# A one-core metaformer layer: expert steps of 512 and 208 slots, expert-interleaved second tiles, two loads of the last stage placed earlier

### What does this kernel compute?

```python
def _L0_ffn_ref(h, gate_w, gate_b, w1, b1, w2, b2):
    B, L, D = h.shape                     # 1, 9216, 256
    C = max(1, math.ceil(1.25 * T / E))   # 1440
    probs = jax.nn.softmax(x @ gate_w + gate_b, axis=-1)
    idx = jnp.argmax(probs, axis=-1)
    prb = jnp.take_along_axis(probs, idx[:, None], axis=1)[:, 0]
    pos = (jnp.cumsum(one_hot, axis=0) * one_hot).sum(-1).astype(jnp.int32) - 1
    kept = pos < C
    buf = jnp.zeros((E, C, D)).at[idx, pos_safe].set(x, mode='drop')
    hmid = jax.nn.relu(jnp.einsum('ecd,edf->ecf', buf, w1) + b1[:, None, :])   # F = 1024
    ybuf = jnp.einsum('ecf,efd->ecd', hmid, w2) + b2[:, None, :]
    y_tok = ybuf[idx, pos_g] * (prb * kept)[:, None]
    return jnp.nan_to_num(y_tok, nan=0.0, posinf=10000.0, neginf=-10000.0)

t = _to_tokens(x)
t = t + _L0_ffn_ref(_ln_t(t), ...)
x = _from_tokens(t, x)
```

### What does the change do?

Fixed steps have 512 slots, free ones 208, and there are 12 free steps, 28 in all. The stride of an expert's slots is 1,440. The plan's tables are ordered by tile number first and expert second. `SHARED` is (4, 5). As a step now fills a bank, the small bound matmul writes to bank 7, which the turned rows of y also use; it sits at other points of a step, with waits on either side. Chunks 0 and 1 of `token_y` are loaded during the last free steps (in the turn of the ninth of them, s = 24), once the rows of the steps before it have landed. The blank rows of the slot table are all written before the power stage. The other edits reorder the tables of the plan to match.

```diff
 E, FF = 8, 1024
 KF = FF // P
 CAP = 1440
-STRIDE = 1536
+STRIDE = CAP
 SLOTS = E * STRIDE
-STEP = 480
-SP_ = 120
+STEP = 512
+SP_ = 128
 SJ = STEP // SP_
 EXPERT_STEPS = 2
 FIXED = E * EXPERT_STEPS
-REST = 192
-RP = 96
+REST = 208
+RP = 104
 RJ = REST // RP
 OWN = EXPERT_STEPS * STEP
 OWN_TILES = -(-(CAP - OWN) // REST)
 CAND = E * OWN_TILES
-SHARED = (1, 2)
+SHARED = (4, 5)
+SURE = (OWN + REST) // (4 * 128)
 FREE = (HW - E * (OWN + 1)) // REST + E
 STEPS = FIXED + FREE
 UNIT_REC = 18
 ROW = C + E + 1
 NO = C + E
-ROWS = SLOTS + 2 * 128
+ROWS = 12288
 BLANK = 12
 UB = 4
...
-        BOUND_SLOTS = [(0, 4), (0, 7)]
-        UNIT_SLOTS = [(0, 4), (0, 6), (1, 0)]
+        BOUND_SLOTS = [(0, 2), (1, 0)]
+        UNIT_SLOTS = [(0, 2), (0, 4), (1, 0)]
...
-        BLANKS = (SLOTS // P + NT) // BLANK + 1
+        BLANKS = (ROWS // P + NT) // BLANK
+
+        def bounds_of(e):
+
+            return banks[:, 7 if e else 6, 496:504]
...
@@ -486,14 +491,6 @@
                 sp.dma_start(unit_free[:, t, :], unit_kept[bass.ds(e, 1), :, :].rearrange("e p n -> p (e n)")
                              ).then_inc(units_loaded, 16)
             load_free_weights(1)
-            for s in range(FIXED, STEPS - 2):
-                load_rows(s + 2)
-                load_free_weights(s - FIXED + 2)
-
-
-            for b in range(2):
-                sp.wait_ge(y_out[b], written_to(STEPS, b))
-
             def load_y(k, m, over):
                 if past(k, 6):
                     hold(sp, summed, k - 5, held)
@@ -501,7 +498,20 @@
                              token_y[bass.ds(k * CHUNK, CHUNK), :].rearrange("(j p) c -> p j c", p=P)
                              ).then_inc(y_loaded[m], 16)
 
-            unrolled(NCH, 6, [(0, load_y)])
+            for s in range(FIXED, STEPS - 2):
+                load_rows(s + 2)
+                load_free_weights(s - FIXED + 2)
+                if s == FIXED + E:
+                    for b in range(2):
+                        sp.wait_ge(y_out[b], written_to(FIXED + E, b))
+                    for k in range(SURE):
+                        load_y(k, k, None)
+
+
+            for b in range(2):
+                sp.wait_ge(y_out[b], written_to(STEPS, b))
+            for k in range(SURE, NCH):
+                load_y(k, k % 6, None)
             for b in range(3):
                 sp.wait_ge(stored[b], 16 * NCH // 3)
...
             def blank_rows(k, m, over):
@@ -567,7 +577,7 @@
                     blank_slots(k - (NCH - 3))
 
             unrolled(NCH, 2, [(1, x_offset), (1, x_part), (1, blank_rows)])
-            for q in range(3, SLOTS // P // BLANK - 2):
+            for q in range(3, ROWS // P // BLANK):
                 blank_slots(q)
...
-            unrolled(NCH, 2, [(0, power), (0, blank_tokens), (0, last_blanks)])
-            pool.iota(limit[:, :, :], pattern=[[0, E], [REST, OWN_TILES]], base=OWN, channel_multiplier=0,
+            unrolled(NCH, 2, [(0, power), (0, blank_tokens)])
+            pool.iota(limit[:, :, :], pattern=[[REST, OWN_TILES], [0, E]], base=OWN, channel_multiplier=0,
...
             def bound(e, n):
 
                 hold(pe, w_peaks, e * (2 * W_PARTS) + (n + 1) * W_PARTS, held)
-                pe.matmul(banks[:, 6, 496 + 4 * n:500 + 4 * n], ones1[:, :], peaks[:, n, :], start=True, stop=True
+                pe.matmul(bounds_of(e)[:, 4 * n:4 + 4 * n], ones1[:, :], peaks[:, n, :], start=True, stop=True
                           ).then_inc(bounded, 1)
 
...
                     if s >= FIXED and f == 4:
                         down(s, 1)
                     if e < E and (s % EXPERT_STEPS, f) in BOUND_SLOTS:
-                        pe.wait_ge(xe_lo, s + (2 if f > 2 else 1))
+                        if s > 1:
+                            pe.wait_ge(y_scaled, rounds_to(s - 1))
                         bound(e, BOUND_SLOTS.index((s % EXPERT_STEPS, f)))
+                    if e < E and f == 4:
+                        pe.wait_ge(unit_steps, e * UNITS + (8 if s % EXPERT_STEPS else 1))
                     if s and f in (4, 6) and (f - 4) // 2 < rounds(s - 1):
                         turn_y(s - 1, (f - 4) // 2)
                     if f == 2 and s < STEPS - 1:
-                        turn_rows(s + 1, e * UNITS + 8 if e < E and s % EXPERT_STEPS else None)
+                        turn_rows(s + 1, None)
             for f in (KF - 3, KF - 2, KF - 1):
                 down(STEPS - 1, f)
             turn_y(STEPS - 1, 0)
```

More of the change, by code:

```diff
@@ L155, in program @@
         unit_all = sb("unit_all", [P, E, UNIT_REC], F32)
-        limit = sb("limit", [1, E, OWN_TILES], F32)
+        limit = sb("limit", [1, OWN_TILES, E], F32)
         first_row = sb("first_row", [1, CAND], F32)
@@ L559, in blank_slots @@
             def blank_slots(q):
-                pool.dma_start(slot_rows[0:SLOTS, :].rearrange("(p r) c -> p r c", p=P)[:, q * BLANK:(q + 1) * BLANK, :],
+                pool.dma_start(slot_rows.rearrange("(p r) c -> p r c", p=P)[:, q * BLANK:(q + 1) * BLANK, :],
                                blank[:, :, :].broadcast_to([P, BLANK, ROW])).then_inc(blanks, 16)
@@ L583, in blank_tokens @@
                                    blank[:, :, 0:C].broadcast_to([P, BLANK, C])).then_inc(blanks, 16)
[L585 to L590, removed]
-            unrolled(NCH, 2, [(0, power), (0, blank_tokens), (0, last_blanks)])
-            pool.iota(limit[:, :, :], pattern=[[0, E], [REST, OWN_TILES]], base=OWN, channel_multiplier=0,
+            unrolled(NCH, 2, [(0, power), (0, blank_tokens)])
+            pool.iota(limit[:, :, :], pattern=[[REST, OWN_TILES], [0, E]], base=OWN, channel_multiplier=0,
                       allow_small_or_imprecise_dtypes=True).then_inc(tables_made, 1)
-            pool.iota(first_row[:, :].rearrange("p (e n) -> p e n", e=E), pattern=[[STRIDE, E], [REST, OWN_TILES]],
+            pool.iota(first_row[:, :].rearrange("p (n e) -> p n e", e=E), pattern=[[REST, OWN_TILES], [STRIDE, E]],
                       base=OWN - SLOTS, channel_multiplier=0, allow_small_or_imprecise_dtypes=True).then_inc(tables_made, 1)
-            pool.iota(of_expert[:, :].rearrange("p (e n) -> p e n", e=E), pattern=[[1, E], [0, OWN_TILES]],
+            pool.iota(of_expert[:, :].rearrange("p (n e) -> p n e", e=E), pattern=[[0, OWN_TILES], [1, E]],
                       base=0, channel_multiplier=0, allow_small_or_imprecise_dtypes=True).then_inc(tables_made, 1)
@@ L1119, in units_w1 @@
                 dve.wait_ge(bounded, e * 2 + 1)
-                dve.tensor_reduce(unit_of(e, Q1), banks[:, 6, 496:500], AXX, ALU.max).then_inc(unit_steps, 1)
+                dve.tensor_reduce(unit_of(e, Q1), bounds_of(e)[:, 0:4], AXX, ALU.max).then_inc(unit_steps, 1)
                 dve.wait_ge(unit_steps, base + 1)
@@ L1144, in units_w2 @@
                 dve.wait_ge(bounded, e * 2 + 2)
-                dve.tensor_reduce(unit_of(e, Q2), banks[:, 6, 500:504], AXX, ALU.max).then_inc(unit_steps, 1)
+                dve.tensor_reduce(unit_of(e, Q2), bounds_of(e)[:, 4:8], AXX, ALU.max).then_inc(unit_steps, 1)
                 dve.wait_ge(unit_steps, base + 8)
@@ L1197, in rank_tiles @@
                 dve.wait_ge(tables_made, 4)
-                dve.tensor_tensor(needed[:, :].rearrange("p (e n) -> p e n", e=E),
-                                  banks[0:1, 3, 0:E].unsqueeze(2).broadcast_to([1, E, OWN_TILES]), limit[:, :, :],
+                dve.tensor_tensor(needed[:, :].rearrange("p (n e) -> p n e", e=E),
+                                  banks[0:1, 3, 0:E].unsqueeze(1).broadcast_to([1, OWN_TILES, E]), limit[:, :, :],
                                   ALU.is_gt).then_inc(plan_steps, 1)
```

### Where does the old version spend its time?

The page is one execution under the profiler, slowest core; times in us unless marked ns, Lnnn a source line. Parts: engine busy times, 40 slices in busy tenths (PEclk is TensorE's granted clock), DMA queues, the critical chain, the costliest instruction groups (busy, mean ns, idle before and its releaser), DMA issues.

```text
span 937.9 us, 16346 instructions
## 1 busy us (share of the span) xinstructions
PE 813.4 (87%) x5707; PEld 602.1 (64%) x5707; DVE 704.3 (75%) x1705; ACT 609.6 (65%) x1027; POOL 264.6 (28%) x297
## 2 busy tenths in 40 slices
PE   5664668899999997999999999999999899898365
PEld 4554637788999986555555555555555888888354
DVE  5997956798889983588888788788865767767453
ACT  5887944662544452677777778787866777777233
POOL 3334045750365565001222111111222311211200
PEclk9886979899999998899999999999999999999775
DMA  6458828620242112834526263544252677765299
GB/s 193 136 175 219 199 81 250 212 81 1 80 127 77 68 62 62 245 117 139 155 106 218 64 229 93 172 133 133 76 176 60 231 249 250 257 227 189 74 384 349
DMA packets 67521, 148.87 MB, mean 159 GB/s; under 512 B 10278, under 2 KB 40090, under 8 KB 61424
## 3 DMA queue, kind: packets, MB, share of 16 engines
q1 hardware_dynamic: 47920, 98.34, 32.4%
q0 software_dynamic: 13648, 39.20, 14.1%
q10 hardware_dynamic: 5872, 10.29, 2.9%
HBM read 82.33 MB, written 69.60 MB: 162 GB/s over the span
## 4 chain that ended last, share of the span: by engine, by line
PE 58%; DVE 14%; DMA 6%; issue 6%; ACT 5%; POOL 1%; SPq 0%; ACTq 0%; POOLq 0%; DVEq 0%
PE banks L1569 17%; PE banks L1547 16%; PE banks L1479 6%; PE banks L1418 4%; DMA out_dram<-planar 4%; PE banks L1471 3%; PE banks L1584 2%; PE banks L1353 2%; PE banks L1345 2%; DMA w_raw<-in_w 2%; ACT y_rows L794 1%; DVE hi L979 1%; DVE h_hl L1245 1%; DVE y_rows L1286 1%; PE banks L1526 1%
## 5 line engine op out<-in xcount | busy, mean ns | idle before, releaser
L1569 PE MATMUL banks<-h_hl,w_hl 128*128 128x480 f16 (+1 forms) x1488 | 252.7, 308 | 9.4 <-DVE y L1262 9.2
L1547 PE MATMUL banks<-x_hl,w_hl 128*128 128x480 f16 (+1 forms) x1488 | 255.0, 308 | 6.1 <-DVE h_hl L1253 6.1
L619 POOL DMA_INDIRECT token_y<-y_rows,number x94 | 98.0, 1042 | 416.0 <-DVE y_rows L1286 401.2
L1245 DVE TENSOR_TENSOR h_hl<-h,h_hl 128x480 f16<-128x480 f32 (+1 forms) x218 | 115.5, 530 | 110.6 <-ACT h L772 108.0
L1569 PEld LDWEIGHTS banks<-h_hl,w_hl 128*128 128x128 f16 x1488 | 135.0, 98 | 92.8 <-DVE h_hl L1253 9.3
L1547 PEld LDWEIGHTS banks<-x_hl,w_hl 128*128 128x128 f16 x1488 | 136.0, 98 | 79.2 <-issue 8.9
L770 ACT ACTIVATE h_hl<-banks,unit_all 128x480 f16<-128x480 f32 x128 | 96.1, 751 | 73.4 <-PE banks L1547 71.7
L772 ACT ACTIVATE h<-banks,unit_all 128x480 f32<-128x480 f32 x128 | 95.2, 744 | 0.0
L770 ACT ACTIVATE h_hl<-banks,unit_free 128x192 f16<-128x192 f32 x120 | 61.6, 513 | 34.6 <-PE banks L1547 15.2
L607 POOL DMA_INDIRECT slot_rows<-ut,slot x56 | 59.7, 1066 | 70.5 <-DVE slot L1102 57.4
L1479 PE MATMUL banks<-wv,fc 128*128 128x256 f32 x288 | 72.7, 384 | 0.0
(11 more groups left out here) (187 smaller groups left out, 1541.5 us busy)
## 6 DMA issues: line engine op xcount, KB each, us to landing
w_hl<-w_kept SPq DMA_DIRECT2D x30, 1024.0 KB, 5.0
w_raw<-in_w SPq DMA_DIRECT2D x16, 1024.0 KB, 6.6
w_kept<-w_hl SPq DMA_DIRECT2D x16, 1024.0 KB, 9.3
slot_rows<-ut POOLq DMA_DIRECT2D x8, 1590.0 KB, 15.0
work<-in_x SPq DMA_DIRECT2D x18, 512.0 KB, 3.8
token_y<-ut POOLq DMA_DIRECT2D x6, 1536.0 KB, 7.3
y_in<-token_y SPq DMA_DIRECT2D x18, 512.0 KB, 11.5
out_dram<-planar ACTq DMA_DIRECT2D x18, 512.0 KB, 6.5
```

Source lines behind the costliest of these rows:

```text
L619: pool.indirect_dma_start(out=token_y[:, :], out_offset=bass.IndirectOffsetOnAxis(number[s % KEEP][0:tile_p, j:j + 1], 0), in_=y_rows[s % ...
L1245: dve.tensor_tensor(lo_part, whole, hi_part, ALU.subtract).then_inc(h_lo, 1)
L1547: last = pe.matmul(o, w1_hl[b][:, wp, u, f * P:(f + 1) * P], x_hl[s % 2][:, xp, u, 0:width(s)], start=n == 0, stop=n == 5)
L1569: last = pe.matmul(banks[:, 3 + u, 0:width(s)], w2_hl[b][:, wp, f, u * P:(u + 1) * P], part[:, hp, 0:width(s)], start=f == 0 and wp + hp = ...
```

### How fast was the old version?

| | before |
|---|---|
| time, median of 3 (range) | 940.18 us (939.38 to 942.52) |
| the profiled execution, own time / span | 939.72 us / 937.9 us |
| TensorE busy | 813.4 us (87%) |
| VectorE busy | 704.3 us (75%) |
| ScalarE busy | 609.6 us (65%) |
| GpSimd busy | 264.6 us (28%) |
| traffic of the DMA engines | 148.87 MB, mean 159 GB/s |

### What was expected?

It took TensorE to bound the fixed steps, VectorE's chain the free steps before the change and TensorE after, DMA the last stage; +21.5 + 1.5 - 29.5 - 3.5 = -10.0 us gave 930.2 us, range 923 to 937.

### Did it help?

New time over old: 0.9769, so faster.

The kernel after takes 918.19 us (median of 4 runs, 917.55 to 920.20); the kernel before took 939.78 us in the same comparison (4 runs). The ratio is 0.9769 (95% interval 0.9743 to 0.9795), a gain of 21.6 us. The profiled execution took 917.71 us with a span of 916.0 us, against 939.72 and 937.9.

A forecast was written before the change was run, and what follows sets the result against it.

The forecast's parts named there:

- The earlier blank writes lie off the path: Blank rows of the slot table, written before the power stage: claimed to lie off the path, with no term in the sum.
- Fixed steps, +21.5 us for width: Fixed steps: 96 matmuls each widen from 480 to 512 columns, 1.35 us a step with wider turns, times 16: +21.5 us.
- Early bound and waits on bank 7, +1.5 us: Fixed steps: three small VectorE operations move ahead of the store of y, plus new waits on bank 7: +1.5 us.
- Free steps, -29.5 us: Free steps: moving recomputed tiles returns the pace to TensorE, 9.7 us a step; the part falls to 119.4 us: -29.5 us.
- the predicted floor of 9.5 us: Free steps: TensorE's busy time of 8.85 us a step plus 0.64 us for wider columns, so at least 9.5 us.
- The last stage, -3.5 us: Last stage, bound by DMA: two chunks loaded earlier give -3.0 us, an earlier first store perhaps 0.5 us more.
- The way to the other side: ScalarE's copies enter the chain, free step 10.6 us; early waits cost 1.5 us more: about 941.5 us; no separate chance.

### Why the time fell by twice what was predicted

The main cause of the gain is in the free steps, and it has two halves. Twelve steps of 208 slots stand in for fifteen of 192, and VectorE's recomputed tiles no longer stand right ahead of the store of y that TensorE waits for. With only the step sizes, the tile order and the places of the bound matmul changed, the kernel took 933.89 us against 940.50 (-6.6 us): its free part was 25.6 us shorter, and its fixed part 22.7 us longer. With everything changed but the recomputed tiles it took 930.23 us, where the full change is about 919.5 us on that chip: those tiles alone are worth 10.7 us by the medians and 8.7 us by the length of the free part, the largest single part.

The cause of the miss is mainly another one, and only in part shown. The forecast lacked 11.6 us of the 21.6. Writing all blank rows ahead of the power stage is worth 5.5 us, give or take 3: with the last two writes put back there the kernel took 925.00 us. In the profiled executions of before and after the fixed and the free steps were 2.1 us better than forecast, and the part ahead of the first expert step was 9.8 us shorter. So some 4 us are left. They would match the shorter wait for a table that the profiled execution shows (4.4 us instead of 8), but this can't be checked in the other executions.

- **"The earlier blank writes lie off the path": wrong, and the step that failed.** They were put at nothing, as bandwidth off the path. But GpSimd, which issued them, also adds up the power for each turn of the power stage. It stood for 10.1 us ahead of one DMA issue, in its own program order, and the chain of waits of the stage goes through this stall. The row was in the timeline of before, and the forecast has no term for this stage, since the diff was read as acting on the expert steps. The value stage started at 212.4 us instead of 220.5. In two kernels with the same first half it started at 216.3 and 216.6 us, since the eight early writes hold up a table load, by 4 to 8 us.
- **Fixed steps, +21.5 us for width: too high.** Fifteen steps took 1.14 us more each, where 1.35 had been predicted, so the term was 18.2 us. Six matmuls of 512 columns take 1.30 us after and six of 480 took 1.22 before, and a step has sixteen such groups, so 1.28 us of it are shown. TensorE's idle time, 0.23 us of 80 before and none after, gives back 0.06 us a step; the rest of the 0.14 isn't traced. The Trainium skill's page "TensorE: Matmul & The Clock Gate" (section "Wait — 56ns, not 53.3ns?") gives N / 2.4 GHz plus 2.5 ns for each warm matmul of N columns. An estimate from that page's figure is 1.295 and 1.215 us for six, and the trace agrees with its 1.30 and 1.22 us.
- **Early bound and waits on bank 7, +1.5 us: too small, and in the wrong place.** No fixed step after the first waits for them. In the first step TensorE's matmuls waited 2.6 us for VectorE's maxima of the weights, against 0.8 us before, and the part from the first `up` to the first y grew by 4.5 us, of which the width is some 1.1. Together with the width the fixed part grew by 21.6 us, where 23.0 was predicted: two errors that partly cancel.
- **Free steps, -29.5 us: -30.2 measured, but errors cancel.** The mechanism is confirmed: with the tiles put back TensorE waited for y again and a step took 10.25 us; with them moved it took 9.49, with TensorE busy for 28.46 us of 28.46. That this is the predicted floor of 9.5 us is partly chance. The 9.74 us a step that it was worked out from is a mean with the short last step (7.26 us) in it. The others took 9.92 us, of which TensorE was busy 9.01, and 0.64 us more for the columns would be 9.65. From the first to the last free y 106.7 us had been predicted; it took 106.9 with the early loads and 102.2 without them.
- **The last stage, -3.5 us: its own part came out, its price was left out.** The part after the last y became 3.5 us shorter. Without the two early loads it was 2.8 us longer again, so the other 0.7 us came without them. But without them the kernel took 919.31 us, the same as the full change within 3 us: the free part then is 4.7 us shorter. The price isn't bandwidth. SyncE waits for rows of y to land before it issues the early loads, and the slot rows of a coming step stand behind this wait in its program: they went out at 832.5 us and landed at 837.8, TensorE had been idle for 3.2 us, and its granted clock then read 0.88 over ten microseconds. The Trainium skill's page "DMA: Bandwidth & Descriptors" (section "Anatomy of one DMA — SWDGE (gpsimd) path") says that "any semaphore wait happens on the issuing sequencer before dispatch"; the trace agrees, with the rows' load issued 1.8 us behind the end of that wait.
- **The way to the other side** was that ScalarE would enter the chain and a free step would take 10.6 us. It did not: a free step of after has no ScalarE piece in its chain, and ScalarE is busy for 50.88 us of 60.

What stays open: what GpSimd waits for at that issue (it was the eleventh large write in all four kernels that stall, but neither the size of the writes nor their number was varied by itself), why the table load takes 4.4 us in one profiled execution and 8 in others, and with it the last 4 us of the miss.

### What carries over to other kernels?

Where an engine both computes for a stage and issues DMAs, look at its timeline for idle time ahead of an issue, also in stages that the change seems to leave alone: a DMA whose bandwidth is off the path can still stop the engine that the path needs. Work that one engine can do for another belongs behind the result that the bottleneck waits for; here two small operations of VectorE in the wrong place cost 0.76 us a step (10.25 against 9.49 us). A load that is put early must not bring its wait along: behind it stand the loads that the running steps need.

### What did the hardware show that had not been expected?

GpSimd issued eight writes of 1.6 MB within 13 us (71.4 to 84.3 us) without a stall, though the slowest landed only after 46.8 us. Yet it stood for 10.1, 10.7, 11.1 and 7.3 us, in the four kernels that write blank slots during the power stage, ahead of the eleventh write of 1.5 to 1.6 MB of the program, each time until 1 to 2 us after the DMA engines had run nearly empty (in the last case they are at 0.26 over 165 to 166 us, and the issue starts at 166.96). Where the ten earlier ones had landed, as in the kernel after, the eleventh at 151.37 us didn't wait.
